# Context key jobs in the self attention's units, and norms in the attentions' blocks

**Trace summary.** How to read it: one execution, slowest core, us unless ns; L and a number is a source line. 1 busy time by engine, 2 the same in 40 slices (tenths; PEclk the granted TensorE clock), 3 DMA queues, 4 the chain that set the end, 5 groups by cost and what they waited for, 6 DMA issues and landing times. The chain is left out here.

```text
span 4557.0 us, 87878 instructions
## 1 busy us (share of the span) xinstructions
PE 3659.8 (80%) x33692; PEld 1702.2 (37%) x33692; DVE 3081.5 (68%) x6261; ACT 2521.8 (55%) x3319; POOL 762.1 (17%) x736
## 2 busy tenths in 40 slices
PE   5999999967966886688866887778866888668879
PEld 2555555533623223332233323332232323332236
DVE  4666666654257994689746994689846895579921
ACT  3555555525243773457733774457834776437733
POOL 2434343330013001210013000130013000130000
PEclk9999999978978997899978998899978999789989
DMA  2000000012023221232123220242223221232201
GB/s 56 1 14 5 10 5 1 1 40 89 27 66 82 51 46 52 64 65 47 30 73 81 48 46 24 67 89 46 38 64 76 48 53 26 67 83 50 46 23 31
DMA packets 208528, 208.57 MB, mean 46 GB/s; under 512 B 29438, under 2 KB 179034, under 8 KB 206938
## 3 DMA queue, kind: packets, MB, share of 16 engines
q1 hardware_dynamic: 208090, 202.69, 18.8%
HBM read 137.55 MB, written 64.18 MB: 44 GB/s over the span
## 5 line engine op out<-in xcount | busy, mean ns | idle before, releaser
L1254 ACT ACTIVATE probs<-psum 128x1024 f32<-128x1024 f32 x1472 | 1496.2, 1026 | 377.0 <-PE psum L1130 359.9
L1269 DVE TENSOR_REDUCE mp<-psum 128x1 f32<-128x400 f32 (+1 forms) x3072 | 1601.1, 570 | 125.4 <-PE psum L1100 124.4
L1143 PE MATMUL psum<-probs,v_ctx 128*9 128x256 f32 (+1 forms) x9984 | 773.9, 383 | 0.0
L1100 PE MATMUL psum<-kst,qst 57*128 57x400 bf16 (+1 forms) x3072 | 523.5, 337 | 294.3 <-DVE mp L1269 232.0
L1130 PE MATMUL psum<-qst,kst 57*128 57x256 bf16 (+1 forms) x5888 | 589.8, 279 | 2.2 <-ACT v_ctx L1223 2.2
L812 DVE TENSOR_REDUCE mp<-psum 128x2 f32<-128x928 f32 (+1 forms) x256 | 287.5, 1123 | 304.9 <-PE psum L631 304.3
L324 POOL TENSOR_SCALAR rstd<-mv 128x2 f32<-128x2 f32 x84 | 19.0, 226 | 2650.9 <-DVE mv L350 2650.4
L1130 PEld LDWEIGHTS psum<-qst,kst 57*128 57x128 bf16 (+1 forms) x5888 | 177.0, 96 | 603.5 <-issue 553.0
L1282 DVE TENSOR_REDUCE nm<-psum 128x2 bf16<-128x512 f32 x448 | 289.9, 693 | 163.2 <-PE psum L1107 152.0
L760 ACT ACTIVATE probs<-psum 128x1024 f32<-128x1024 f32 (+1 forms) x256 | 248.3, 970 | 162.3 <-PE psum L657 156.3
L1100 PEld LDWEIGHTS psum<-kst,qst 57*128 57x128 bf16 x3072 | 150.6, 93 | 497.3 <-DVE mp L1269 341.5
(11 more groups left out here) (199 smaller groups left out, 4661.9 us busy)
## 6 DMA issues: line engine op xcount, KB each, us to landing
kst<-k_ctx_parts SPq DMA_DIRECT2D x192, 200.1 KB
kst<-k_ctx_parts SPq DMA_DIRECT2D x192, 100.1 KB
qst<-q_parts SPq DMA_DIRECT2D x224, 56.0 KB
kst<-k_self_parts SPq DMA_DIRECT2D x192, 56.0 KB
qst<-q_ctx_parts SPq DMA_DIRECT2D x192, 56.0 KB
kst<-k_ctx_parts SPq DMA_DIRECT2D x192, 50.0 KB
l_moe_w<-in_L_w SPq DMA_DIRECT2D x32, 256.0 KB, 2.7
W<-in_layers SPq DMA_DIRECT2D x7, 1155.0 KB
```

Of the source, the lines that this page charges most:

```text
L1100: mm = pe.matmul(psum[:, bank(n + hh), 0:cut[c + 1] - cut[c]], qst[rows, r, j, qt * P:(qt + 1) * P], kst[rows, r, j, cut[c]:cut[c + 1]], s ...
L1143: mm = pe.matmul(psum[VW * c:VW * c + VC, AB, 0:S], v[0:n, b, t, 4 * quad + c, :], probs[0:n, m % NP, (2 * hh + j) * S:(2 * hh + j + 1) * ...
L1254: act.activation(probs[0:n, s % NP, :], psum[0:n, slot(("step", s)):slot(("step", s)) + 2, :].rearrange("p a n -> p (a n)"), ACT.Exp, scal ...
L1269: dve.tensor_reduce(mp[:, u % 2, 2 * j + qt, hh, c:c + 1], psum[:, bank(n + hh), 0:cut[c + 1] - cut[c]], op=ALU.max, axis=AX.X).then_inc(m ...
```

**Old kernel.**

| what | us |
|---|---|
| kernel before, median of 3 runs (4538.43 to 4556.23) | 4553.8 |
| the profiled execution's own time | 4558.77 |
| its span in the trace | 4557.0 |
| busy PE, DVE, ACT, POOL | 3659.8, 3081.5, 2521.8, 762.1 |
| 2361.0 to 2411.5, the self attention's units in one layer: busy PE, DVE, ACT, POOL | 39.12, 33.21, 37.90, 0.00 |
| 2431.0 to 2500.0, the cross attention's jobs and first maxima in that layer: busy PE, DVE, ACT, POOL | 45.20, 49.75, 21.68, 40.22 |
| 2500.0 to 2790.0, its units: busy PE, DVE, ACT, POOL | 251.56, 258.13, 227.44, 0.00 |

**Task.**

```python
for i in range(NL):                                   # NL = 6
    xn = _adaln(x, noise_emb, n1_w[i], n1_b[i])
    q, k, v = jnp.split(xn @ qkv_w[i].T, 3, axis=-1)
    q, k = _rope(q), _rope(k)
    x = x + _attn(q, k, v, src_mask).reshape(B, L, D) @ so_w[i].T
    xn = _adaln(x, noise_emb, n2_w[i], n2_b[i])
    q = _rope((xn @ cq_w[i].T).reshape(B, L, H, HD))
    k = _rope((context @ ck_w[i].T).reshape(B, LC, H, HD))
    v = (context @ cv_w[i].T).reshape(B, LC, H, HD)
    x = x + _attn(q, k, v, ctx_mask).reshape(B, L, D) @ co_w[i].T
    xn = _adaln(x, noise_emb, n3_w[i], n3_b[i])
    x = x + (jax.nn.gelu(xn @ f1_w[i].T + f1_b[i]) @ f2_w[i].T + f2_b[i])
```

**Patch.** The norm ahead of an attention is no block of its own any more. norm_turned returns its five engine programs, and attention runs them at the head of its own block; a job waits for the batches it reads. The norms ahead of the feed forward and the experts keep a block (alone). The sixteen context key jobs are passed to the self attention as later: job i runs in its unit i. The product stands behind the value products of step 2i + 1, the rotation on VectorE in the same step, hi and rest two steps on, mid three steps on, tot and lo on GpSimd as they come, and the stores on SyncE behind the row and the loads of unit i + 2. In the cross attention the keys of the first two units are loaded ahead of the norm, and a unit's query load waits for one or two query jobs. GpSimd's last_part runs one job behind its sum in place of two.

```diff
+        later_at = {KT * i + 1: NJ + i for i in range(len(later))}
+        high_at = {s + 2: j for s, j in later_at.items()}
+        rest_at = dict(high_at)
+        middle_at = {s + 3: j for s, j in later_at.items()}
...
+            if s in later_at:
+                uses["job", later_at[s]], count = count, count + 2
...
+                for u in keys_first:
+                    load_keys(u)
+                norm.sync(sp)
...
                     rows(u)
                     if u + LOADS_AHEAD < UNITS:
                         load(u + LOADS_AHEAD)
+                    if 0 <= u - 2 < len(later):
+                        store(NJ + u - 2)
+                for i in range(max(0, UNITS - 2), len(later)):
+                    store(NJ + i)
...
+                def later_job(j):
+
+                    job, n = jobs[j], uses["job", j]
+                    wait(pe, max_read, n - MBANKS + 1)
+                    pe.matmul(psum[:, bank(n), 0:job["n"]], job["w"], job["rhs"], start=True, stop=True).then_inc(straight_made, 1)
+                    wait(pe, max_read, n - MBANKS + 2)
+                    pe.matmul(psum[:, bank(n + 1), 0:job["n"]], job["ws"], job["rhs"], start=True, stop=True).then_inc(swapped_made, 1)
...
                     for u, t in pv_steps[s]:
                         product(u, t)
+                    if s in later_at:
+                        later_job(later_at[s])
...
                     if s in turn_at:
                         rows(turn_at[s])
+                    if s in high_at:
+                        high(high_at[s])
+                    if s in middle_at:
+                        middle(middle_at[s])
...
+                def later_job(j):
+                    job, n, use = jobs[j], jobs[j]["n"], uses["job", j]
+                    of = lambda a: a.rearrange("p (b s) -> p b s", s=job["cos"].shape[2])
+                    dve.wait_ge(straight_made, j + 1)
+                    wait(dve, total_made, j - JB + 1)
+                    dve.tensor_tensor(of(mixA[:, j % JB, 0:n]), of(psum[:, bank(use), 0:n]), job["cos"], ALU.mult).then_inc(max_read, 1)
+                    dve.wait_ge(swapped_made, j + 1)
+                    dve.tensor_tensor(of(mixB[:, j % JB, 0:n]), of(psum[:, bank(use + 1), 0:n]), job["sin"], ALU.mult).then_inc(max_read, 1)
...
                         normalise(turn_o_at[s])
+                    if s in later_at:
+                        later_job(later_at[s])
+                    if s in rest_at:
+                        remainder(rest_at[s])
...
-                    if j >= 2:
-                        last_part(j - 2)
-                for j in range(max(0, NJ - 2), NJ):
-                    last_part(j)
+                    if j >= 1:
+                        last_part(j - 1)
+                last_part(NJ - 1)
+                for j in range(NJ, len(jobs)):
+                    total(j)
+                    if j > NJ:
+                        last_part(j - 1)
+                if later:
+                    last_part(len(jobs) - 1)
...
-            attention(bufs, S, k_self_d, v_self, o_tok, jobs, vjobs, par, needed=self_jobs)
-            norm_turned(z_sb, modulate=(w("n2"), w("n2b")), project=(o_tok, oTT, w("so"), None))
+            attention(bufs, S, k_self_d, v_self, o_tok, norm, jobs, vjobs, par, needed=self_jobs, later=later)
+            norm = norm_turned(z_sb, modulate=(w("n2"), w("n2b")), project=(o_tok, oTT, w("so"), None))
...
-            attention(bufs, SC, k_ctx_d, v_ctx, o_tok, jobs, vjobs, par, needed=lambda u: NTOK // 512 + 4 * (u // QUADS + 1))
-            norm_turned(z_sb, modulate=(w("n3"), w("n3b")), project=(o_tok, oTT, w("co"), None))
+            attention(bufs, SC, k_ctx_d, v_ctx, o_tok, norm, jobs, vjobs, par, needed=lambda u: u // QUADS // 2 + 1)
+            alone(norm_turned(z_sb, modulate=(w("n3"), w("n3b")), project=(o_tok, oTT, w("co"), None)))
```

More of the change, by code:

```diff
@@ L63, in key_tiles, with __init__ @@
     return [(k, min(P, n - k)) for k in range(0, n, P)]
+class Programs:
+    def __init__(self, sync, tensor, scalar, gpsimd, vector, made, last):
+        self.sync, self.tensor, self.scalar, self.gpsimd, self.vector = sync, tensor, scalar, gpsimd, vector
+        self.made, self.last = made, last
 class Unit:
@@ L269, in norm_turned, with sync, tensor @@
         STAGES = 5
+        def sync(sp):
+            for to, frm in loads:
+                sp.dma_start(to, frm).then_inc(loaded, 16)
+            wait(sp, loaded, 16 * len(loads))
+        def tensor(pe):
+            if modulate is not None:
+                w = modulate[0]
+                pe.matmul(psum[:, 6, 0:B], w[:, 0:P], condT[:, :], start=True, stop=True)
+                pe.matmul(psum[:, 6, B:2 * B], w[:, P:2 * P], condT[:, :], start=True, stop=True).then_inc(mod_made, 1)
+            for i in range(B + STAGES):
+                b = i
+                if project is not None and b < B:
+                    wait(pe, turned_out, b - 1)
+                    for q in range(QT):
+                        mm = pe.transpose(psum[:, b % 2, q * P:(q + 1) * P], project[0][:, b, q, :], ident[:, :])
+                    mm.then_inc(turned, 1)
+                b = i - 1
+                if project is not None and 0 <= b < B:
+                    pe.wait_ge(turned_out, b + 1)
+                    wait(pe, proj_read, b - 1)
+                    for q in range(QT):
+                        o = psum[:, 2 + b % 2, q * D:(q + 1) * D]
+                        at = b * S + q * P
+                        mm = pe.matmul(o, project[1][:, at:at + P], project[2], start=True, stop=project[3] is None)
+                        if project[3] is not None:
+                            mm = pe.matmul(o, ones_row[0:1, :], project[3], start=False, stop=True)
+                    mm.then_inc(proj_made, 1)
+                b = i - 3
+                if 0 <= b < B:
+                    pe.wait_ge(norm_done, QT * (b + 1))
+                    wait(pe, affine_done, b - 1)
+                    for q in range(QT):
+                        mm = pe.transpose(psum[:, 4 + b % 2, q * P:(q + 1) * P], xhat[:, QT * b + q, :], ident[:, :])
+                    mm.then_inc(transposed, 1)
@@ new lines, in scalar, with gpsimd @@
+        def scalar(act):
+            if project is not None:
+                for b in range(B):
+                    act.wait_ge(turned, b + 1)
+                    act.activation(project[1][:, b * S:(b + 1) * S], psum[:, b % 2, 0:S], ACT.Copy).then_inc(turned_out, 1)
+        def gpsimd(pool):
+            for b in range(B):
+                own = slice(QT * b, QT * (b + 1))
+                pool.wait_ge(aggr_done, QT * (b + 1))
+                pool.tensor_scalar(rstd[:, own], mv[:, own, 1], EPS, None, ALU.add).then_inc(eps_added, 1)
+                pool.wait_ge(eps_added, b + 1)
+                pool.tensor_tensor(rstd[:, own], rstd[:, own], nhalf[:, own], ALU.pow).then_inc(rstd_done, 1)
@@ new lines, in vector @@
+        def vector(dve):
+            if modulate is not None:
+                wb = modulate[1]
+                dve.wait_ge(mod_made, 1)
+                dve.tensor_scalar(scl[:, :], psum[:, 6, 0:B], wb[:, 0:1], 1.0, ALU.add, ALU.add).then_inc(mod_ready, 1)
+                dve.tensor_scalar(bia[:, :], psum[:, 6, B:2 * B], wb[:, 1:2], None, ALU.add).then_inc(mod_ready, 1)
+                dve.wait_ge(mod_ready, 2)
+            for i in range(B + STAGES):
+                b = i
+                if b < B:
+                    tiles = range(QT * b, QT * (b + 1))
+                    if project is not None:
+                        dve.wait_ge(proj_made, b + 1)
+                        own = slice(QT * b, QT * (b + 1))
+                        dve.tensor_tensor(src[:, own, :], src[:, own, :], psum[:, 2 + b % 2, 0:QT * D].rearrange("p (t d) -> p t d", t=QT),
+                                          ALU.add).then_inc(proj_read, 1)
+                        dve.wait_ge(proj_read, b + 1)
+                    for t in tiles:
+                        dve.bn_stats(stats[:, t, :], src[:, t, :]).then_inc(stat_done, 1)
+                    dve.wait_ge(stat_done, QT * (b + 1))
+                    for t in tiles:
+                        dve.bn_aggr(mv[:, t, :], stats[:, t, :]).then_inc(aggr_done, 1)
+                b = i - 1
+                if 0 <= b < B:
+                    dve.wait_ge(rstd_done, b + 1)
+                    for t in range(QT * b, QT * (b + 1)):
+                        dve.tensor_scalar(xhat[:, t, :], src[:, t, :], mv[:, t, 0:1], rstd[:, t:t + 1],
+                                          ALU.subtract, ALU.mult).then_inc(norm_done, 1)
+                b = i - 2
+                if 0 <= b < B:
+                    s = scl[:, b:b + 1] if modulate is not None else affine[0]
+                    o = bia[:, b:b + 1] if modulate is not None else affine[1]
+                    dve.wait_ge(transposed, b + 1)
+                    dve.tensor_scalar(xnT[:, b * S:(b + 1) * S], psum[:, 4 + b % 2, 0:S], s, o,
```

(102 more changed lines are left out.)

**Forecast.** Six layers bound the kernel: 41 us saved less 38 added is 3 us a layer, 13 by TensorE's bound alone; 7 taken, plus 3 once, 45 in all. Predicted 4508 us, 8 times in 10 between 4430 and 4590.

**After the run.** Change in run time: +2.3%.

The changed kernel took 4653.14 us (4649.26 to 4656.76, 4 runs), the kernel before 4553.91 us beside it: a ratio of 1.0226, 95% interval 1.0208 to 1.0243. It is 99 us slower, where 46 us less was forecast.

What follows compares the result with a forecast made beforehand.

Steps and rivals of the forecast that it cites:

- The head of the cross attention: Sixteen context key jobs removed there, two query jobs left: unit 0 ends near 2463, 38 us less a layer.
- The border ahead of the self attention: Block border ahead of the self attention removed: about 3 us more saved, 41 us a layer with the head.
- the first attention's norm: First attention's norm, counted once for the whole kernel: 3 us saved.
- The step that failed: Self attention's units: SyncE's row of maxima behind the low part's store gives near 5.9 us a unit, 36 us more.
- TensorE's bound: Self attention's units: a job's two added products alone give 5.2 to 5.4 us a unit, 28 us added a layer.
- The end of the self attention's block: After the self attention's 16 units: about 2 us more a layer.
- The way to slower: Row's landing behind stores takes 3 us or more; units 6.7 us, kernel near 4605 us; slower given 0.21.

**Why the prediction was wrong.**

The main cause of the 99 us is SyncE's order in the self attention's units. The stores of a key job's three parts stand in the queue ahead of the row of maxima and of the operand loads of a unit three ahead, and SyncE waits there for ScalarE's and GpSimd's parts (25 of 68 us, 21 of them for ScalarE's middle part). The loads land too late for TensorE's next maxima, TensorE stands for up to 2.4 us, and its granted clock falls to half after it. With the stores moved one unit later, and nothing else, the kernel took 4528.3 us in place of 4653.1.

Point by point:

- **The head of the cross attention.** The forecast was 38 us a layer, about 3 of them for the border ahead of it; 34.3 us was measured. The mechanism was right, most of the sizes too. From the norm's first row to the last query rotation it was 16.0 us in place of 18.0, so the border gave 2.0. The first maxima began 11.6 us after the end of the last query rotation, where perhaps 9 was assumed: SyncE alone needed 8 us to issue the twelve stores of the two query jobs. The sixteen pairs took 22.8 us, the 1.4 each that was assumed. One reading was wrong and left the sum alone: the first maxima in the kernel before did not wait for the last key job, which was rotated at 2487.33 us, more than 20 us behind them. SyncE had stored five of the sixteen when it issued unit 0's loads, and the last seven were rotated among its maxima.
- **The border ahead of the self attention.** About 3 us a layer was forecast, 1.4 measured in the change, and 2.7 with the norms alone moved and the low part two jobs behind its sum. About 3 us once for the first attention's norm does not stand out: in the six traces with this norm moved the six layers began between 4.1 us sooner and 0.7 us later than before.
- **The step that failed: near 5.9 us a unit, 36 us a layer for the self attention's units.** The layer lost 48.7 us there: 6.5 up to the first normalisation and 42.2 from there to the last, in nine intervals of 7.5 us in place of 3.85 and in six shorter ones, 22.5 us in place of 13.0 together. I had followed SyncE's queue from the low part's store to the row behind it, and stopped at the row. Behind the row stand five load issues, 2.2 to 3.2 us of SyncE's time, and some 1.7 us of landing, and the maxima of a later unit need them. With the loads four units ahead in place of three, and the row left where it was, the kernel took 4544.7 us and a unit 5.61 us. So the row, which I took for the tightest wait, hid behind the work but for 2.3 us a layer in the last units; the loads were the wait.
- **The granted clock.** No term stood for it. In the units it was 1.00 before, 0.83 after, and 1.00 again with the stores moved. In nine units the waits for loads come to 7.7 us, 0.86 a unit. The value products with the key job took 2.53 us at the full clock, and 0.9 to 2.3 us more in the five of the nine units in which the clock was halved for part of them, 8.5 us in all or 0.94 a unit. Together they are 1.8 of the 1.9 us between 7.5 and 5.6. So by the rows the waits themselves are about half of that loss and the clock is the other half; no run held one apart from the other.
- **TensorE's bound, 5.2 to 5.4 us.** Close: 5.61, but the reason is another. TensorE still waits 0.9 us a unit for VectorE's maxima. With the second product and rotation of each moved job left out, a unit took 4.95 us, less by the rotation and its hand-off (0.66 us), not by a product's 0.8.
- **The end of the self attention's block.** About 2 us was forecast, 3.9 measured (6.2 in place of 2.3), and it is there in every kernel with the key jobs in these units. The last store was issued at 2491.09 us, and the next block's first product ran at 2494.92.
- **The low part one job behind its sum.** I had read it in the diff and given it no price. With the norms moved and the key jobs at the cross attention's head it cost 40 us (4570.0 against 4529.9 with two behind), some 2.3 us a layer of it at the self attention's head, whose four jobs the change has too. Its share in the change, near 14 us by that (an estimate), wasn't run by itself.
- **The way to slower.** It was named with its place, SyncE's queue behind the stores, but with the wrong member of it, and its 6.7 us a unit and 4605 us were still too low.

The sum as measured: 34.3 + 1.4 = 35.7 us saved a layer, against 48.7 + 3.9 = 52.6 added, so about 17 lost, six times over. With the order mended the self units still cost 27.1 us more a layer than before (4.0 up to the first normalisation and 23.1 from there on), most of what the head gives: the layer then takes 478.2 us in place of 483.5, and the kernel is 0.7% faster. That is about what the norms alone give with the low part two jobs behind, 0.6%.

**What to carry to other kernels.**

When work moves into a pipelined loop, follow an in-order issue queue to the end of its iteration: whatever stands behind a new wait is late by it, and the loads at the end of the queue, with the longest lead, may hold up more than the urgent small one in the middle. A store that nobody needs soon belongs where its wait holds up nothing that is needed sooner; one unit of distance was worth 125 us here. And an order within a helper (a part one or two jobs behind) that costs little after the move may be dear in the place that the work came from, so take the parts of a change singly.

**What the runs showed of the hardware.**

TensorE's granted clock fell behind waits of 1.7 to 2.4 us for the loads: 0.83 over nine units with them, 1.00 in the same units without. The fall came not in the wait but behind it: after the wait from 2440.69 to 2442.56 it came with the value products of 2445.01, some 2.5 us on, and by 2449.2 the full clock was back; after the one that ended at 2396.68 the scores of 2397.37 were slowed already. A load of 2 KB landed about 1.7 us after its issue began here (zeros issued at 2440.90, maxima released at 2442.56), with the 56 KB loads and the stores of the parts around it, 76 GB/s in that stretch.
